# Moving a schedule into tables: steps of an LSTM loop that carries attention and feed-forward work between its gates

## The diff under test

1. The pieces of each chunk of the second attention, which stood at fixed offsets from a start that left out the last four steps of each 32, get a step each in a table (`PLAN`); the start of the feed-forward pieces is a list (`FFN_STEPS`).
2. The generator of `side(1)` is advanced by a number of pieces for each step and place (`VEC_GAP` between c and the tanh of c, `VEC_REST`, `ACT_REST`, `PE_REST` after the step's own work), and several of its pieces on DVE are cut in two.
3. The f16 high and low parts of h are kept for all steps; the f32 copy of h (`hist`, one DVE instruction a step) is gone. The first feed-forward product takes three f16 products in place of one f32 product; GpSimd makes the two parts of `w1`. The four gelus of a piece go two to a step.
4. In the front, keys are scaled, split and transposed ahead of queries; ACT copies the transposed keys and DVE the transposed queries, the scaled values come after them, a table load of ACT stands ahead of this, and the first scores wait for their own groups.

```diff
-        h_off = sb("h_off", [P, 2, B, 3], F16)
-        h_low = sb("h_low", [P, 2, B, 3], F16)
...
-        hist = vaug[:].rearrange("p t h v -> p (t h v)")[:, 0:S * B].rearrange("p (t b) -> p t b", b=B)
+        h_parts = vaug[:].rearrange("p t h v -> p (t h v)").bitcast(F16)[:, 0:2 * S * B * 3].rearrange("p (a t b s) -> p a t b s", a=2, t=S, b=B)
+        h_off, h_low = h_parts[:, 0], h_parts[:, 1]
+        w1_parts = ada_w[:].bitcast(F16)[:, 0:2 * FF].rearrange("p (a n) -> p a n", a=2)
...
-        PAIR_EVERY = (7, 7, 7, 7, 5, 6, 6, 6)
-        SCORES_FROM = 8
-
-        def pair_from(c, q):
-            return SCORES_FROM + PAIR_EVERY[c] * q
-
...
+        PLAN = {
+            0: dict(co=0, ct=1, qk=(2, 2), qz=(3, 4), kt=5, vp=(6, 7), vb=(8, 9), sc=(), mx=(), ex=(11, 12, 13, 14, 15, 16, 17, 18), tn=(), pv=(), nm=20, to=21, ot=22),
+            1: dict(co=0, ct=1, qk=(2, 3), qz=(4, 5), kt=5, vp=(6, 7), vb=(8, 8), sc=(8, 9, 13, 14), mx=(10, 10, 15, 15),
+                    ex=(11, 11, 12, 12, 16, 16, 17, 17), tn=(12, 12, 13, 13, 17, 17, 18, 18), pv=(15, 15, 18, 19), nm=20, to=21, ot=22),
+            2: dict(co=10, ct=13, qk=(16, 16), qz=(18, 19), kt=19, vp=(20, 22), vb=(26, 27), sc=(23, 24, 33, 34), mx=(28, 31, 35, 36),
...
+                    tn=(145, 146, 147, 148, 151, 152, 153, 154, 157, 158, 162, 163, 164, 165, 166, 167),
+                    pv=(154, 155, 160, 161, 166, 167, 168, 169), nm=170, to=171, ot=172),
+            7: dict(co=143, ct=146, qk=(149, 150), qz=(152, 153), kt=153, vp=(162, 163), vb=(168, 169),
+                    sc=(164, 165, 170, 172, 175, 176, 180, 181), mx=(171, 172, 177, 178, 183, 184, 189, 190),
+                    ex=(172, 173, 173, 174, 178, 178, 179, 179, 184, 184, 185, 185, 190, 190, 191, 191),
+                    tn=(173, 174, 175, 176, 179, 180, 181, 182, 185, 186, 187, 188, 191, 192, 193, 194),
+                    pv=(182, 183, 184, 185, 193, 194, 195, 196), nm=197, to=198, ot=199),
+        }
+        FFN_STEPS = [201, 207, 214, 224, 230, 236, 242, 248]
+
+        VEC_GAP = "000101111100111010011101100001111000000000000000000000110000000100110000010"
+        VEC_REST = "233343440402113030041334322004012020000000002202020000440023222000432023333"
+        ACT_REST = "000000000000000100100000000120000000003000123030300000000000120012000100000"
+        PE_REST = "000000000000000000000000000000000000100012121212001112222300000000000000000"
 
         SOON = 8
         INPUTS_AT = {STEPS - 4: (0, 2), STEPS - 3: (2, 4), STEPS - 2: (4, 6), STEPS - 1: (6, 9)}
-        free_steps = [t for t in range(S) if t % STEPS not in INPUTS_AT]
...
-            i = free_of.get(t)
-            if i is not None:
-                for c, i0 in CHUNK_FROM.items():
-                    if 0 <= i - i0 < chunk_span(c):
-                        yield c, i - i0
...
-        VEC_AT = dict(second=0, joined=0, log1=12, log2=15, moved=25, v_ready=37, squared0=39, squared1=42, squared2=46, squared3=51,
-                      f1_factor=60, fed=64, third=71, fourth=76)
-        ACT_AT = dict(bent=11, log1=14, log2=23, moved=31, v_turned=35, up0=37, up1=40, up2=44, up=62, third=69, fourth=75)
-        PE_AT = dict(projected=30, v_turned=33, up0=35, up1=38, up2=41, up3=47, normed=51)
...
-        FFN_FROM = free_steps[CHUNK_FROM[7] + values_end(7)] + 3
-        FFN_EVERY = 6
+            for c in range(1, CHUNKS):
+                if PLAN[c]["co"] <= t <= PLAN[c]["ot"]:
+                    yield c
+
         PIECES = [(c, 0, P) for c in range(CHUNKS - 1)] + [(CHUNKS - 1, 0, P - VP), (CHUNKS - 1, P - VP, P)]
         LAST = len(PIECES) - 1
-        FFN_STEPS = [FFN_FROM + FFN_EVERY * c for c in range(CHUNKS - 1)] + [S - VP // B]
 
...
-                if 0 <= t - t0 < 6:
+                if 0 <= t - t0 < 7:
...
+
+            pool.wait_ge(pv_mm, len(UNITS) // 2)
+            nc.gpsimd.memset(h_off[:, :, :, 0], -1.0).then_inc(h_consts, 1)
+            nc.gpsimd.memset(h_off[:, :, :, 1], 0.0).then_inc(h_consts, 1)
+            pool.wait_ge(w1_ready, 1)
+            nc.gpsimd.tensor_copy(w1_parts[:, 0], w1s[:]).then_inc(w1_ready, 1)
+            pool.wait_ge(w1_ready, 2)
+            nc.gpsimd.tensor_tensor(w1_parts[:, 1], w1s[:], w1_parts[:, 0], ALU.subtract).then_inc(w1_ready, 1)
...
-            act.wait_ge(qk_scaled, 1)
-            nc.scalar.activation(q_pair[:, :, 0:2, :], doubled(qk_f[:, 0:TILES * H, :]), ACT.Copy).then_inc(q_high, 1)
...
+            nc.scalar.preload_act_table_set(TANH_EXP)
...
+            act.wait_ge(qk_scaled, 1)
+            nc.scalar.activation(k_pair[:, :, 0:SLOTS:2, :], doubled(qk_f[:, TILES * H:2 * TILES * H, :]), ACT.Copy).then_inc(k_high, 1)
+            act.wait_ge(qk_scaled, 2)
+            nc.scalar.activation(q_pair[:, :, 0:2, :], doubled(qk_f[:, 0:TILES * H, :]), ACT.Copy).then_inc(q_high, 1)
             for g in range(NG):
-                act.wait_ge(q_turned, g + 1)
-                nc.scalar.activation(qS[:, g, :], bank[:, NG + g, :].bitcast(F16), ACT.Copy).then_inc(qT_ready, 1)
+                act.wait_ge(k_turned, g + 1)
+                nc.scalar.activation(kS[:, g, :], bank[:, g, :].bitcast(F16), ACT.Copy).then_inc(kT_ready, 1)
...
+            nc.scalar.mul(w1s[:], w1s[:], W_SCALE).then_inc(w1_ready, 1)
...
-                    act.wait_ge(y_mm, p - 1)
-                for f in range(FC):
+                if fs[0] == 0:
+                    act.wait_ge(ff_mm, p + 1)
+                    if 2 <= p < LAST:
+                        act.wait_ge(y_mm, p - 1)
+                for f in fs:
                     nc.scalar.activation(gel[:, c % 2, f, a:z], bank[:, c % 2, f * P + a:f * P + z], ACT.Gelu,
-                                         scale=1.0 / H_SCALE, bias=b1s[:, f:f + 1]).then_inc(gel_ready, 1)
-
-            rest = Pace(second, ACT_AT, "bent")
+                                         scale=1.0 / A_SCALE, bias=b1s[:, f:f + 1]).then_inc(gel_ready, 1)
...
                 for p, i in feeding(t):
-                    if i == 2:
-                        gelu(p)
+                    if i in (2, 3):
+                        gelu(p, range(2 * i - 4, 2 * i - 2))
             gelu(LAST)
 
         @block.vector
...
-            for a in (0, 1):
+            for a in (1, 0):
...
+            vec.wait_ge(qk_scaled, 2)
+            vec.wait_ge(k_high, 1)
+            V.tensor_tensor(k_pair[:, :, 1:SLOTS:2, :], doubled(q_f[:, n:2 * n, :]), k_pair[:, :, 0:SLOTS:2, :], ALU.subtract).then_inc(k_low, 1)
+            vec.wait_ge(q_high, 1)
+            V.tensor_tensor(q_pair[:, :, 2:SLOTS, :], doubled(q_f[:, 0:n, :]), q_pair[:, :, 0:2, :], ALU.subtract).then_inc(q_low, 1)
+            for g in range(NG):
+                vec.wait_ge(q_turned, g + 1)
+                V.tensor_copy(qS[:, g, :], bank[:, NG + g, :].bitcast(F16)).then_inc(qT_ready, 1)
             vec.wait_ge(zeros, 2)
             V.tensor_tensor(vaug[:].rearrange("p t h v -> p (t h) v")[:, :, 0:HD], q_f[:, 2 * n:3 * n, :],
                             hn_g[:, 2 * n:3 * n].unsqueeze(2).to_broadcast([P, TILES * H, HD]), ALU.mult).then_inc(vaug_ready, 1)
-            vec.wait_ge(qk_scaled, 2)
-            vec.wait_ge(q_high, 1)
-            V.tensor_tensor(q_pair[:, :, 2:SLOTS, :], doubled(q_f[:, 0:n, :]), q_pair[:, :, 0:2, :], ALU.subtract).then_inc(q_low, 1)
-            vec.wait_ge(k_high, 1)
-            V.tensor_tensor(k_pair[:, :, 1:SLOTS:2, :], doubled(q_f[:, n:2 * n, :]), k_pair[:, :, 0:SLOTS:2, :], ALU.subtract).then_inc(k_low, 1)
 
 
             vec.wait_ge(ld_xtb, 64)
...
             step(V.scalar_tensor_tensor(xsq[:], mvx[:, :, 1], float(D), xsq[:], ALU.mult, ALU.add))
-            for g in range(NG):
-                vec.wait_ge(k_turned, g + 1)
...
-                        if i % 2:
-                            yield
+                        yield
                     for i in range(SIDE):
...
-                        V.tensor_tensor(f1q[:, f], f1T[:, f], f1T[:, f], ALU.mult).then_inc(f1_sq, 1)
+                        V.tensor_tensor(f1q[:, f, 0:256], f1T[:, f, 0:256], f1T[:, f, 0:256], ALU.mult)
+                        yield
+                        V.tensor_tensor(f1q[:, f, 256:512], f1T[:, f, 256:512], f1T[:, f, 256:512], ALU.mult).then_inc(f1_sq, 1)
...
                 vec.wait_ge(gates_act, t + 1)
@@ -1350,21 +1356,18 @@
                 V.tensor_scalar(h_fac[:, k, :, 2], gates[:, k, 0:B], 1.0, 0.5 * H_SCALE, ALU.add, ALU.mult)
                 vec.wait_ge(p_ready, t + 1)
                 V.scalar_tensor_tensor(gates[:, 1 - k, 4 * B:5 * B], pr[:, k, B:2 * B], 0.5, pr[:, k, 0:B], ALU.mult, ALU.add).then_inc(c_new, 1)
-                rest.go(t, 1)
+                go_on(second, VEC_GAP, t)
 
                 vec.wait_ge(th_act, t + 1)
-                V.tensor_tensor(h_off[:, k, :, 2], h_fac[:, k, :, 2], h_fac[:, k, :, 1], ALU.mult).then_inc(h_ready, 1)
+                V.tensor_tensor(h_off[:, t, :, 2], h_fac[:, k, :, 2], h_fac[:, k, :, 1], ALU.mult).then_inc(h_ready, 1)
```

(154 more changed lines are left out.)

88 lines of the change are left out of this document (40 added, 48 removed).

## The computation

```python
def reference(x, cond_1024, ...):                      # x: (4, 256, 128), cond: (4, 128)
    x = x + attn(cond_block(x, cond_1024[:, None, :]))  # cond_block: hyperbolic adaLN attention + MLP, 16 heads
    x = x + ffn(lstm(x, cond_1024))
    return x

def attn(x, W_dq, W_uq, W_dkv, W_uk, W_uv, W_o):        # "the second attention": causal, 16 heads of 8
    c_q, c_kv = x @ W_dq, x @ W_dkv
    Q, K, V = heads(c_q @ W_uq), heads(c_kv @ W_uk), heads(c_kv @ W_uv)
    return merge(softmax(mask(Q @ K.T / sqrt(8))) @ V) @ W_o

def lstm(x, h0, Wx, Wh, b):                             # 256 steps, one after another
    def step(carry, xw_t):
        prev_h, prev_c = carry
        a = xw_t + prev_h @ Wh                          # (4, 512)
        i, f, o = sigmoid(a[:, :H]), sigmoid(a[:, H:2*H]), sigmoid(a[:, 2*H:3*H])
        next_c = f * prev_c + i * tanh(a[:, 3*H:])
        next_h = o * tanh(next_c)
        return (next_h, next_c), next_h
    return scan(step, (h0, 0), x @ Wx + b)

def ffn(x, w1, b1, w2, b2):
    return gelu(x @ w1 + b1) @ w2 + b2                  # 128 -> 512 -> 128
```

## Where the time went without the edit

| | us |
|---|---|
| measured, median of 3 runs | 602.72 (601.52 to 603.11) |
| the profiled execution, its own time | 603.73 |
| its span in the profile | 601.6 |
| first and last gate tanh of the loop (L799) start | 156.4 and 593.4 |
| busy: PE, PEld | 417.1, 320.7 |
| busy: DVE, ACT, POOL | 380.2, 241.0, 20.5 |
| the chain that ended last: PE, DVE, ACT, issue | 39%, 35%, 19%, 6% |

### Profiler output for the unedited kernel

How to read it: one execution, slowest core, us unless ns; L and a number is a source line. 1 busy time by engine, 2 the same in 40 slices (tenths; PEclk the granted TensorE clock), 3 DMA queues, 4 the chain that set the end, 5 groups by cost and what they waited for, 6 DMA issues and landing times.

```text
span 601.6 us, 16120 instructions
## 1 busy us (share of the span) xinstructions
PE 417.1 (69%) x6237; PEld 320.7 (53%) x6237; DVE 380.2 (63%) x2221; ACT 241.0 (40%) x936; POOL 20.5 (3%) x31
## 2 busy tenths in 40 slices
PE   3353866678655986995457576767767684797996
PEld 2233644456544754874345454554555463676774
DVE  8889248367777656467755666667677766445442
ACT  1247866364334344234233343343343333333332
POOL 8021000000000000000000000000000000000000
PEclk9576886595555565555555555555555555556555
DMA  7400000000000000000000000000000000000000
GB/s 192 103 0 1 3 3 1 1 2 0 2 1 3 2 2 2 1 2 2 2 1 2 3 2 2 2 3 3 2 2 3 1 3 2 6 6 6 10 8 8
DMA packets 8968, 5.97 MB, mean 10 GB/s; under 512 B 2004, under 2 KB 8252, under 8 KB 8892
## 3 DMA queue, kind: packets, MB, share of 16 engines
q1 hardware_dynamic: 7708, 4.03, 2.7%
q10 hardware_dynamic: 1184, 0.92, 0.5%
HBM read 4.42 MB, written 0.52 MB: 8 GB/s over the span
## 4 chain that ended last, share of the span: by engine, by line
PE 39%; DVE 35%; ACT 19%; issue 6%; DMA 1%; ACTq 0%; DVEq 0%
PE bank L1727 15%; ACT h_fac L801 7%; DVE h_off L1356 6%; DVE pr L1349 5%; ACT gates L799 5%; PE bank L1554 5%; DVE gates L1352 4%; DVE h_fac L1350 3%; DVE mx L1289 2%; PE bank L1456 2%; PE bank L1627 2%; ACT ta L788 1%; PE bank L1623 1%; PE bank L1592 1%; PE bank L1529 1%
## 5 line engine op out<-in xcount | busy, mean ns | idle before, releaser
L1727 PE MATMUL bank<-h_off,wha 128*128 128x4 f16 x1020 | 69.0, 172 | 117.7 <-DVE h_off L1356 112.8
L1727 PEld LDWEIGHTS bank<-h_off,wha 128*128 128x128 f16 x1020 | 51.7, 109 | 172.6 <-DVE h_off L1356 168.9
L799 ACT ACTIVATE gates<-bank 128x16 f32<-128x16 f32 x256 | 47.2, 184 | 165.5 <-PE bank L1727 164.7
L801 ACT ACTIVATE h_fac<-gates 128x4 f32<-128x4 f32 x256 | 53.1, 207 | 113.4 <-DVE gates L1352 113.4
L1349 DVE SCALAR_TENSOR_TENSOR pr<-gates 128x8 f32<-128x8 f32 x256 | 42.4, 166 | 87.6 <-ACT gates L799 86.1
L1356 DVE TENSOR_TENSOR h_off<-h_fac 128x4 f16<-128x4 f32 x256 | 43.2, 169 | 63.8 <-ACT h_fac L801 63.4
L1727 PE MATMUL bank<-h_low,wha 128*128 128x4 f16 x1020 | 63.5, 167 | 0.0
L1727 PE MATMUL bank<-h_off,whb 128*128 128x4 f16 x1020 | 62.7, 166 | 0.0
L1358 DVE TENSOR_TENSOR_SCAN h_low<-h_fac,h_off 128x12 f16<-128x12 f32 x256 | 46.8, 183 | 8.7
L1554 PE MATMUL bank<-kT,qz 32*128 32x32 f32 (+7 forms) x256 | 51.1, 530 | 0.4 <-ACT kT L765 0.4
L1727 PEld LDWEIGHTS bank<-h_low,wha 128*128 128x128 f16 x1020 | 46.9, 104 | 0.0
(11 more groups left out here) (291 smaller groups left out, 729.1 us busy)
## 6 DMA issues: line engine op xcount, KB each, us to landing
x_tm<-in_x ACTq DMA_DIRECT2D x1, 512.0 KB, 5.3
x_tb<-in_x SPq DMA_DIRECT2D x4, 128.0 KB, 2.6
wf<-in_L_cond_w_f SPq DMA_DIRECT2D x2, 256.0 KB, 3.4
out_y<-tb SPq DMA_DIRECT2D x7, 64.0 KB, 2.8
ada_w<-in_L_cond_w_ada SPq DMA_DIRECT2D x1, 384.0 KB
ada_b<-in_L_cond_b_ada ACTq DMA_DIRECT2D x1, 384.0 KB, 5.8
w1s<-in_L_ffn_w SPq DMA_DIRECT2D x1, 256.0 KB
w2s<-in_L_ffn_w SPq DMA_DIRECT2D x1, 256.0 KB
```

What stands on the lines that cost most here:

```text
L799: nc.scalar.activation(gates[:, k, 0:GW], src, ACT.Tanh, scale=1.0 / A_SCALE).then_inc(gates_act, 1)
L801: nc.scalar.activation(h_fac[:, k, :, 1], gates[:, 1 - k, 4 * B:5 * B], ACT.Tanh, scale=0.5).then_inc(th_act, 1)
L1727: ins = T.matmul(acc[:, g * B:(g + 1) * B], w[:, g, :], h, start=False, stop=True, skip_group_check=True)
```

## Expected

Time was set by two chains: the front up to the first scores, then 256 recurrence steps of 1.60 us each when undisturbed. Savings of 4 + 5 + 3 + 3 + 1 = 16 us gave 586.5 us, range 579 to 594.

## Measured

The kernel now needs 3.6% less time.

The changed kernel takes 580.17 us (median of 4, 579.85 to 580.42) where the kernel before takes 602.55: ratio 0.9636, 95% interval 0.9623 to 0.9649, 22.4 us less. The time lies just inside the forecast range. The span went from 601.6 to 578.5 us.

A forecast was written before the change was run, and what follows sets the result against it.

The forecast's parts named there:

- The base of 1.60 us a step: In the recurrence of 256 steps: each step lasts 1.60 us when nothing is in its way.
- The front, 4 us kept: Up to the first scores: scaled values off the path, copies beside the other operand's transposes; 4 us less, kept to the loop.
- The second half's chain, 5 us: In the 32 loop steps carrying this chain: cutting its pieces and counting them out returns about half of 10.7 us, 5 us.
- The gelus, 3 us: In the loop's feed-forward pieces: four gelus (1.14 us) exceed about 0.8 us of room, two to a step fit; 3 us less.
- The other steps, 3 us: In the rest of the loop: better placed attention, with the dropped copy of h, gives 3 us.
- The tail, 1 us: After the loop: 1.93 us of f32 products become f16 ones, 1 us less.

## Review

### Why the prediction was right, and which terms were not

**The main cause.** The kernel became 22.4 us faster because its 256 serial steps are shorter, 416.5 in place of 437.0 us, and they are shorter because the carried pieces no longer overfill single steps: 57 of the 255 intervals between gate tanhs were longer than 1.63 us, and 31 are now. With the tables and counts alone on top of the kernel before, 586.2 us were measured (0.9706 of the kernel before) and a loop of 420.1 us, 16.9 of the 20.5 us. With the attention's and the feed-forward's pieces put back at their old steps in the changed kernel, 601.2 us (0.9972) and a loop of 437.3 us. The mean granted clock of TensorE was 0.57 of 2.4 GHz before and after.

**The base of 1.60 us a step: right.** Quiet steps take 1.60 us in both kernels, and after the change 224 of 255 intervals lie within 1.63 us, where 198 did.

**The front, 4 us kept: right in size, wrong in keeping.** The prediction gave the reordered front 4 us that last to the loop. The front alone brought the loop forward by 4.4 us (599.0 us, ratio 0.9925). In the changed kernel only 1.1 us arrived. The step that failed: I costed what GpSimd was given (two writes of 1024 elements) at nothing. They held two tiny DVE instructions on the path for 4.15 and 3.48 us. With the two writes moved to ACT these took 0.77 and 0.17 us, and the stretch from the first of them to the loop 21.8 us in place of 24.15: the writes cost 2.4 us. In the kernel before, and with the front alone, that stretch took 21.1 us; the remaining 0.7 us also came with the kept f16 parts of h and what they need, and what makes them is not shown. The Trainium skill, "SBUF — State Buffer", section "Who interferes with whom", says that DVE and GpSimd contend for one port pair where a DVE instruction runs in a two-port mode, which `tensor_scalar` can enter, and that the loser waits in full. The trace agrees: both held instructions are `tensor_scalar`, and they end within 0.05 us of GpSimd's last write, while a `tensor_reduce` just ahead of them ran beside GpSimd in 0.74 us (0.75 before). The wait spanned all three GpSimd instructions in a row (130.66 to 135.25 us). That the writes cause it is shown by moving them; that it is the port is the Trainium skill's explanation.

**The second half's chain, 5 us: right in kind, and the reason given is not enough.** Steps 32 to 63, which carry the rest of `side(1)`, gained 7.3 us. The prediction gave 5 us to cutting the chain's pieces and counting them out. With the counts kept and the attention back at its old steps that stretch took 63.4 us, 1.5 more than before the change, since heavy pieces of both met in steps 50 to 53. The counts pay only with the attention's new steps; what these give without the counts was not run. A part is the clock: in the kernel before, the granted clock is 0.50 in steps 45 to 61; in the changed one it rises at step 55. With the tables and counts alone it rises at step 57, and the stretch gained 5.4 us.

**The gelus, 3 us: wrong, 0.5 us.** The prediction took 1.14 us for four gelus less 0.8 us of room on ACT, 0.35 us for each of seven feed-forward pieces, plus part of the first. With four gelus in a step again, the first piece's step grew from 2.65 to 3.15 us. At the other pieces the gelus' step took 1.72 to 1.73 us in place of 1.60, so the surplus was 0.12 us and not 0.35; and the next step, which holds 1.6 us of f32 products on PE and lasts 1.75 us in the changed kernel, fell to 1.62. Two limits in neighbouring steps covered each other, and splitting the gelus alone gained nothing there. With those products split over two steps, the gelus two to a step and the table load in a step of its own, no step behind that load took more than 1.61 us.

**The other steps, 3 us: wrong, 12.7 us.** This is the largest error. I counted 15.7 us of surplus in steps 64 to the end, kept back most of it as unavoidable without naming what it was, and left out steps 0 to 31. The gate inputs cost only 0.19 us a chunk; most of the rest was two carried pieces in one step, as in step 166, where PE carried a score piece of one chunk and the query and key products of the next and the step took 2.55 us. By the starts of the gate tanhs, the change took 3.2 of 4.1 us of surplus away in steps 0 to 31 and 10.0 of 14.2 us from 64 on, the gelus' 0.5 included. The dropped copy of h has at most 2.2 us of the loop: put back, the loop went from 416.4 to 418.6 us, 0.6 of it at two steps where the clock rose a step later.

**The tail, 1 us: right, 1.5 us.** With the f32 product and the copy back, the stretch behind the last gate tanh took 8.2 us again and not 6.8.

In the sum, errors of opposite sign met: 16 us forecast, 22.4 measured; the loop gave 20.5 for a forecast of 11, and 3.1 us of the front's gain were lost ahead of the loop, for which there was no term. That the time fell within the range of 579 to 594 us is in part luck: with the two writes moved to ACT the ratio was 0.9598, which is 578.3 us, below the range. The loop's gain was nearly twice what I gave it.

### What to carry to other kernels

In a serial loop with carried work, list the length of every step first: the surplus over a quiet step is the most that placement can give, and a step with two carried pieces on the bottleneck engine is where it lies. Giving each piece its own step was worth 17 us of 603 here. The parts of such a table are fitted to one another: the counts kept without the attention's new steps gave nothing (601.2 us). A surplus in one step can hide one in the next, so take a pair of steps as a unit before you price a split. Work handed to an "idle" GpSimd was not free here; look at what DVE does on the path at that time, and for DVE instructions of a few columns with durations of microseconds.

### What was not expected of the hardware

- Less matrix work made steps longer. With f16 products in place of f32 ones, at two steps that also hold gate inputs, the granted clock of TensorE stayed at 0.50 (1.2 GHz) where it had risen to 1.00 (2.4 GHz), and the four steps took 9.65 us and not 7.97. Issuing those products twice brought the clock to 1.00 and the four steps to 8.81 us. In the changed kernel such a rise comes at step 55, with PE busy throughout since step 50 (steps 53 to 56: granted clock 0.50, 0.50, 0.68, then 1.00). With the same pieces in these steps it came at step 56 with the two constant writes on ACT or the copy of h back, which cost 0.5 and 0.6 us, and at step 57 with the tables alone, which cost 1.5 us; what sets it is open. The changed kernel, by windows (stretch, length, busy us of PE, PEld, DVE, ACT, POOL, then the granted clock):

```profile
242.81:244.83 2.02, 2.02 (x21) 2.02 (x22) 0.71 (x5) 0.39 (x2) 0.00 (x0) 0.50 0.00 0
244.83:247.05 2.22, 2.22 (x21) 2.16 (x22) 1.34 (x10) 0.40 (x3) 0.00 (x0) 0.50 0.00 0
247.05:249.03 1.98, 1.98 (x21) 1.97 (x22) 1.34 (x10) 0.39 (x2) 0.00 (x0) 0.68 0.00 0
249.03:250.62 1.59, 1.47 (x21) 1.29 (x21) 0.71 (x5) 0.40 (x3) 0.00 (x0) 1.00 0.06 15
```

- Two profiles of the same kernel differed by 1.5 us at the start of the loop, with a granted clock of 0.71 and 0.59 from 42 to 62 us and loops of the same length. All ten profiles of kernels with the new front fall into these two groups: with 0.70 to 0.73 the first of the two DVE instructions that GpSimd can hold starts at 130.3 to 131.3 us, with 0.59 at 132.7 to 132.9. What decides between the two is open.
- A write of 1024 f16 elements with a stride of three took 3.65 us for two on ACT (1.91 and 1.93 us, overlapping), about as on GpSimd (1.80 and 1.85 us), so moving it did not make it shorter; it only left DVE alone.
